# Attention and FFN on eight cores: the scores of half the heads as three products of rounded parts

## Chip, cores and metric

The kernel runs on the 8 cores of one Trainium2 chip. Each core does 2 of the 16 batch entries by itself; nothing is exchanged between cores. The metric is the device time of the slowest core in microseconds (us). Before the change it is 111.94 us, the median of three runs (111.58 to 112.13).

## The reference

A layer with a cross attention and a low-rank FFN, all in fp32, on x and ctx of 16 x 64 x 512:

```python
x = x + attention(layernorm(x), ctx)    # 32 query heads, 8 key/value heads (groups), D = 128, RoPE
x = x + ffn(layernorm(x))
# attention: q = x @ Wq (512 x 4096), k = ctx @ Wk, v = ctx @ Wv (512 x 1024 each), then per head
scores = (q @ k.T) / sqrt(128);  scores = where(mask == 0, -1e9, scores)
out = softmax(scores) @ v;  ... @ Wo    # Wo is 4096 x 512
# ffn: H = (x @ U1) @ V1 + b1; gate, up = halves of H; ((silu(gate) * up) @ U2) @ V2 + b2
```

Four query heads share one key/value head; they are a group. There are eight groups, 0 to 7.

## The kernel before, in words

Each core has P = 128 rows: 2 entries of 64 rows. A group's projection (`q`, g) is a product of 128 x 512 rows with 512 x 512 weights, in 4 chunks of the contraction. A unit of weights (k, v or q of a group, or the part of Wo that belongs to group g, called `o`) is 1 MB and comes by one DMA into one of six slots of `raw`.

**Rounded parts.** TensorE takes fp32 operands in two passes. To avoid them, most weight chunks are split: ScalarE writes the rounded part `wh` (type fp32r), VectorE writes the rest `wl = raw - wh`, also rounded. With the other operand split in the same way (`xh`, `xl`; `ch`, `cl`; `oh`, `ol`), a product is h·h + h·l + l·h: three rounded products in place of one fp32 product. `SPLIT` says how many of a unit's four chunks are done so; the others stay fp32 (`raw,xf`, `raw,cf`). `PIECES` lists the splits, two chunks each, in the order of their units. The tables `HIGH_*` and `LOW_*` say how many of them ScalarE and VectorE do at each place of each stage.

**Stages.** Every engine has its own queue, written out by hand, and semaphores tie them together. Stage s (0 to 7) on TensorE (lines 694 to 713): the scores of group s (`scores`, line 618), the transposition of the probabilities of s - 1, the first half of the projection of q of s + 2, the transposition of the rotated queries of s + 1 into the PSUM bank TQ (`transpose_rows`, line 604), the second half of the projection, `BEFORE[s]` chunks of the output product (`output`, into the bank YB), the attention product of s - 1 (`attend`), `AFTER[s]` more output chunks. In stage 1 the projections of keys and values of groups 4 to 7 stand in between. Behind stage 7 come the column sums of U1 (line 668), the rest of the output chunks (`DRAIN`), the last output unit in two halves of 256 columns, and the FFN.

VectorE in stage s (lines 516 to 529): `mask_scores(s)` (mask and maximum, lines 501 and 503), `LOW_A[s]` splits, the reciprocal of the sums, `LOW_B[s]` splits, the RoPE products of q of s + 2 (`rope_products`, two instructions from the projection's bank), the lower part of the heads' outputs of s - 1 (`o_lower`), `LOW_C[s]` splits. ScalarE in stage s (lines 374 to 389): splits, the copy of the transposed probabilities, `exp(s)`, the copy of the transposed queries of s + 1 out of TQ into `qT` (`queries`, line 341), splits, `o_high(s - 1)`, splits. GpSimd adds the two RoPE products (`rot`) and divides by the sums.

**Scores before.** Queries and keys lie transposed and in fp32 in `qT` and `kT` (`keys`, line 322, scales them while copying). The scores of a group are four products, one for each pair of heads and entry. The weights are 128 x 128 queries, 64 columns of keys stream past:

```python
ins = nc.tensor.matmul(SB[:, c0:c0 + S],
                       qT[:, g % 2, b, 2 * p:2 * p + 2, :].rearrange("p h q -> p (h q)"),
                       kT[:, g, b * S:(b + 1) * S], start=True, stop=True)
```

The next group's transposition may overwrite TQ when ScalarE has copied from it (`tq_ok`).

Of the kernel before, what the change touches and what calls it, by code (L numbers as in the profile page):

```python
# [5 lines left out]
F32 = mybir.dt.float32  # L6
F32R = mybir.dt.float32r
I32 = mybir.dt.int32
U8 = mybir.dt.uint8
ALU = mybir.AluOpType  # L10
ACT = mybir.ActivationFunctionType
AX = mybir.AxisListType

P = 128
NCORES = 8
NB, S, E = 16, 64, 512
H, KVH, D = 32, 8, 128
GH = H // KVH
# [3 lines left out]
SCALE = float(D) ** -0.5  # L22
MASKED = -1e9

B = NB // NCORES
# [3 lines left out]
NG = KVH  # L29
# [23 lines left out]

START_HIGH = [2, 1, 1]
START_LOW = [1, 3]
HIGH_A = [1, 1, 0, 0, 0, 0, 0, 0]
HIGH_B = [1, 0, 1, 0, 0, 0, 0, 0]
HIGH_C = [2, 1, 1, 2, 0, 0, 1, 0]
HIGH_D = [2, 2, 2, 3, 3, 3, 3, 0]
LOW_A = [1, 1, 3, 2, 3, 2, 2, 1]  # L60
LOW_B = [1, 1, 1, 3, 0, 0, 1, 0]
LOW_C = [3, 0, 0, 0, 0, 0, 1, 3]
assert sum(START_HIGH + HIGH_A + HIGH_B + HIGH_C + HIGH_D) == len(PIECES)
assert sum(START_LOW + LOW_A + LOW_B + LOW_C) == len(PIECES)
NTH_PIECE = {piece: n for n, piece in enumerate(PIECES)}
# [1 line left out]
WARM_START = 12  # L67


BEFORE = [0, 0, 0, 2, 0, 0, 3, 3]  # L70
AFTER = [0, 0, 4, 2, 2, 3, 3, 2]
DRAIN = [1]
INNER = 3
OUTS = 3
# [4 lines left out]

ROPES = [("k", 0), ("q", 0), ("q", 1), ("k", 1), *(("q", _g) for _g in range(2, NG))]  # L80
NTH_ROPE = {u: n for n, u in enumerate(ROPES)}


def xattn_ffn(nc, t):
    es = ExitStack()
    with es:
        def sb(name, shape, dt=F32):
            return es.enter_context(nc.sbuf_tensor(name, shape, dt))
# [4 lines left out]
        def sem(name):  # L93
            return es.enter_context(nc.semaphore(name))
# [11 lines left out]
        wh, wl = sb("wh", [P, PARTS, MAXSPLIT, E], F32R), sb("wl", [P, PARTS, MAXSPLIT, E], F32R)  # L106

        t1, t2, rot = sb("t1", [P, 2, E]), sb("t2", [P, 2, E]), sb("rot", [P, 2, E])
        kT = sb("kT", [P, KVH, P])
        values_sb = sb("values", [P, KVH * D])  # L110
        qT = sb("qT", [P, 2, B, GH, S])
        mask_raw = y[:, 0:2 * B * S].bitcast(I32)
        mask8 = sb("mask8", [P, 2 * B * S], U8)

# [11 lines left out]
        b2b = sb("b2b", [P, E])  # L126
        hT = xf
        pr = sb("pr", [P, P])
        gated, acted = sb("gated", [P, INNER, P]), sb("acted", [P, INNER, P])
        zT = sb("zT", [P, P])  # L130

        ident = sb("ident", [P, P])
# [3 lines left out]
        ve, std, root, refine = (sb(n, [P, 1]) for n in ("ve", "std", "root", "refine"))  # L136
        ones = sb("ones", [P, P])

        diag, means, csum, rank = (v[:, i, 0:P] for v in (t1, t2) for i in range(2))
        warm = sb("warm", [P, 4])  # L140

        QB = [bank("QB0"), bank("QB1")]
        YB, TQ, TP, SB = (bank(n) for n in ("YB", "TQ", "TP", "SB"))
# [18 lines left out]
        hi_ok, lo_ok, projected_ok, output_ok = (sem(n) for n in ("hi_ok", "lo_ok", "projected_ok", "output_ok"))  # L162
        rope_mul, v_ok = sem("rope_mul"), sem("v_ok")
        rot_ok, tq_full, tq_ok, xf_ok, xl_ok = (sem(n) for n in ("rot_ok", "tq_full", "tq_ok", "xf_ok", "xl_ok"))
        fill_ok, s_full = sem("fill_ok"), sem("s_full")
        sm_masked, sm_max, sm_exp, sm_inv, sm_ok = (
            sem(n) for n in ("sm_masked", "sm_max", "sm_exp", "sm_inv", "sm_ok"))
# [67 lines left out]
        def _(pool):  # L235
# [33 lines left out]
            for s in range(NG):  # L269
# [3 lines left out]
                if s + 2 < NG:  # L273
                    rotate(NTH_ROPE["q", s + 2])

# [6 lines left out]
        def _(act):  # L282
            act.dma_start(pos[:], t["pos"]).then_inc(pos_in, 16)

            def copy(dst, src):
                return nc.scalar.activation(dst, src, ACT.Copy)  # L286
# [27 lines left out]
            def tq():  # L314
                return TQ[:].rearrange("p (h q) -> p h q", h=GH)
# [5 lines left out]

            def keys(i):
                act.wait_ge(tq_full, NTH_ROPE["k", i] + 2)
                nc.scalar.activation(kT[:, i * GH:(i + 1) * GH, :], tq(), ACT.Copy, scale=SCALE).then_inc(tq_ok, 1)

            def values(i):
                act.wait_ge(*multiplied(("v", i)))
# [13 lines left out]
            def queries(g):  # L341
                act.wait_ge(tq_full, NTH_ROPE["q", g] + 2)
                if g >= 2:
                    act.wait_ge(s_full, g - 1)
                copy(qT[:, g % 2].rearrange("p b h q -> p h b q"),
                     TQ[:].rearrange("p (h b q) -> p h b q", h=GH, b=B)).then_inc(tq_ok, 1)

            def exp(g):
# [25 lines left out]
            for s in range(NG):  # L374
                high(HIGH_A[s])
                if s == 1:
# [3 lines left out]
                exp(s)  # L380
                high(HIGH_B[s])
                if s + 1 < NG:
                    queries(s + 1)
                high(HIGH_C[s])
                if s >= 1:
                    o_high(s - 1)
                high(HIGH_D[s])
                if s == 1:
# [27 lines left out]
        def _(dve):  # L416
# [34 lines left out]
            def low(n):  # L451

                for u, a in split[:n]:
                    b = min(a + 2, SPLIT[u])
                    dve.wait_ge(hi_ok, NTH_PIECE[u, a] + 1)
                    tt(wl[:, pslot(u), a:b], raw[:, slot(u), a:b], wh[:, pslot(u), a:b].bitcast(F32),
                       ALU.subtract).then_inc(lo_ok, 1)
                del split[:n]
# [4 lines left out]
            def rope_products(r):  # L463

                dve.wait_ge(*multiplied(ROPES[r]))
                if r == 0:
                    dve.wait_ge(rope_in, 16)
                if r >= 2:
                    dve.wait_ge(rot_ok, r - 1)
                q = projected(*ROPES[r])[:]  # L470
                tt(t1[:, r % 2].rearrange("p (h d) -> p h d", h=GH), q.rearrange("p (h d) -> p h d", h=GH), cos, ALU.mult)

                tt(t2[:, r % 2].rearrange("p (h t d) -> p h t d", h=GH, t=2),
                   q.rearrange("p (h t d) -> p h t d", h=GH, t=2)[:, :, ::-1, :], sin, ALU.mult).then_inc(rope_mul, 1)

            def rows_lower():
                dve.wait_ge(tq_ok, 1)
                tt(xl[:], TQ[:].rearrange("p (c q) -> p c q", c=EC), xh[:].bitcast(F32), ALU.subtract).then_inc(xl_ok, 1)

            dve.wait_ge(ch_ok, 1)  # L480
            tt(cl[:], cf[:], ch[:].bitcast(F32), ALU.subtract).then_inc(cl_ok, 1)
            dve.wait_ge(x_in, 16)
# [6 lines left out]
            low(START_LOW[0])  # L489
            rope_products(0)  # L490
            rope_products(1)
            low(START_LOW[1])

            def mask_scores(g):
                if g == 0:
# [20 lines left out]
            for s in range(NG):  # L516
                mask_scores(s)
                if s == 0:
                    rope_products(2)
                low(LOW_A[s])  # L520
                if s == 0:
                    rope_products(3)
                sums(s)
                low(LOW_B[s])
                if s + 2 < NG:
                    rope_products(NTH_ROPE["q", s + 2])
                if s >= 1:
                    o_lower(s - 1)
                low(LOW_C[s])
            o_lower(NG - 1)  # L530
# [35 lines left out]
        def _(pe):  # L566
# [22 lines left out]
            def project(u, steps=range(CHUNKS)):  # L589
                kind, i = u  # L590

                if kind == "v" and i == 1:
                    pe.wait_ge(rope_mul, NTH_ROPE["k", 1] + 1)
                elif kind == "k" and i == 1 or kind == "q" and i >= 2:
                    pe.wait_ge(rope_mul, NTH_ROPE[kind, i - (1 if kind == "k" else 2)] + 1)
                if kind == "q":
# [7 lines left out]
            def transpose_rows(src, fill):  # L604

                if fill >= 1:
                    pe.wait_ge(tq_ok, fill)
                if fill == 1:
                    pe.wait_ge(xl_ok, 1)
                for c in range(GH):  # L610
                    ins = nc.tensor.transpose(TQ[:, c * P:(c + 1) * P], src[:, c * P:(c + 1) * P], ident[:])  # L611
                return ins
# [5 lines left out]
            def scores(g):  # L618
                pe.wait_ge(tq_ok, NTH_ROPE["q", g] + 2)
                if g >= 1:  # L620
                    pe.wait_ge(sm_masked, g)
                for p in range(2):
                    for b in range(B):
                        c0 = (p * B + b) * S
                        ins = nc.tensor.matmul(SB[:, c0:c0 + S],  # L625
                                               qT[:, g % 2, b, 2 * p:2 * p + 2, :].rearrange("p h q -> p (h q)"),
                                               kT[:, g, b * S:(b + 1) * S], start=True, stop=True)
                ins.then_inc(s_full, 1)

            def transpose_probs(g):  # L630
# [63 lines left out]
            for s in range(NG):  # L694
# [13 lines left out]
                if s + 2 < NG:  # L708
                    project(("q", s + 2), range(2, CHUNKS))
                outputs(BEFORE[s])  # L710
                if s >= 1:
                    attend(s - 1)
                outputs(AFTER[s])
            column_sums()
# [7 lines left out]


            pe.wait_ge(tq_ok, 1 + len(ROPES))
            for i, half in enumerate((TQ, TP)):
                pe.wait_ge(y_ok, i + 2)
                for c in range(2):
                    ins = nc.tensor.transpose(half[:, c * P:(c + 1) * P], y[:, (2 * i + c) * P:(2 * i + c + 1) * P],
                                              ident[:])
                ins.then_inc(hT_full, 1)  # L730
# [20 lines left out]
            for c in range(CH):  # L751
                r = rows(c)
                if c >= INNER:
                    pe.wait_ge(silu_ok, c - INNER + 1)
                nc.tensor.matmul(GATE[c % INNER][0:r, 0:P], v1[:, c * P:c * P + r], pr[:], start=True,  # L755
                                 stop=True).then_inc(gate_full, 1)
                if c >= INNER:
                    pe.wait_ge(act_ok, c - INNER + 1)
                nc.tensor.matmul(UPB[c % INNER][0:r, 0:P], v1[:, INTER + c * P:INTER + c * P + r], pr[:], start=True,  # L759
                                 stop=True).then_inc(up_full, 1)  # L760
# [68 lines left out]
```

## Time and profile before

| | |
|---|---|
| median of three runs | 111.94 us (111.58 to 112.13) |
| profiled execution, its own time | 111.95 us |
| its span, first to last instruction, on the slowest core | 110.1 us (the cores: 108.2 to 110.1) |
| TensorE products busy | 99.5 us (90%), 508 records |
| TensorE weight loads busy | 73.6 us (67%), 508 records |
| VectorE busy | 76.1 us (69%) |
| ScalarE busy | 68.1 us (62%) |
| GpSimd busy | 28.8 us (26%) |
| moved by DMA | 25.02 MB, mean 227 GB/s |

The page gives one execution on its slowest core. Busy time is the share of the span in which an engine has an instruction under way. Products on TensorE are pipelined, so their records overlap; a record's length is not what it costs in a stream, the distance from start to start is. An fp32 product leaves two records, a rounded one leaves one. The forms give fp32r inputs as f32. PEld is the loading of weights, which may lie beside the product before. The chain of waits follows the work that ended last back from the end: each piece is what released the next, or the instruction ahead on the same engine.

### The profile page before, as it was taken

How to read it: one execution, taken by the hardware profiler on the slowest of the kernel's cores; microseconds unless marked ns; L12 is line 12 of the kernel's file. 1: busy time of each engine (PE TensorE's matmuls, PEld its weight loads, DVE VectorE, ACT ScalarE, POOL GpSimd, SP SyncE). 2: the span in 40 equal slices, each digit the busy share in tenths (PEclk: the TensorE clock that was granted, in tenths of full speed). 3: DMA queues.
4: the chain of work that ended last, by engine and by line, in shares of the span. 5: the costliest groups of instructions: out<-in, count | busy, mean ns of one | idle time of the engine just before them, and what ended most of it. 6: DMA issues, size and time to landing. Idle time of an engine off the chain costs nothing.

```text
span 110.1 us, 1556 instructions; the slowest of 8 cores (108.2 to 110.1 us)
## 1 busy us (share of the span) xinstructions
PE 99.5 (90%) x508; PEld 73.6 (67%) x508; DVE 76.1 (69%) x125; ACT 68.1 (62%) x154; POOL 28.8 (26%) x28
## 2 busy tenths in 40 slices
PE   6966969899979999999999999999999998399980
PEld 6922515276547776778867688696868697299950
DVE  0048028718997989998999999849877947633521
ACT  5026061346877599999969699699972623644510
POOL 3030004750498306155144051512301000300000
PEclk9999999999999999999999999999999999967999
DMA  1799999999999999999999998059998600000002
GB/s 25 206 245 316 320 332 327 348 306 330 327 348 345 315 327 315 318 348 336 333 301 295 324 303 241 12 155 268 197 314 282 220 3 0 0 9 0 0 0 95
DMA packets 6615, 25.02 MB, mean 227 GB/s; under 512 B 1104, under 2 KB 1584, under 8 KB 4432
## 3 DMA queue, kind: packets, MB, share of 16 engines
q1 hardware_dynamic: 6416, 24.80, 72.1%
q0 software_dynamic: 48, 0.13, 0.3%
q8 instruction: 4, 0.07, 0.2%
q10 hardware_dynamic: 144, 0.00, 0.1%
q14 instruction: 3, 0.02, 0.1%
HBM read 24.67 MB, written 0.26 MB: 226 GB/s over the span
## 4 chain that ended last, share of the span: by engine, by line
PE 64%; DMA 11%; SPq 9%; DVE 7%; POOL 2%; issue 2%; ACT 2%; DVEq 0%
PE YB L584 22%; PE QB L584 17%; DMA raw<-wk_d 11%; SPq L218 8%; PE SB L625 6%; PE OB L648 5%; PE TQ L611 4%; PE QB L755 2%; PE OB L748 2%; POOL rot L252 2%; PE TP L635 2%; DVE wl L418 2%; DVE t L418 1%; DVE y L418 1%; PE OB L759 1%
## 5 line engine op out<-in xcount | busy, mean ns | idle before, releaser
L418 DVE TENSOR_TENSOR wl<-raw,wh 128x1024 fp32r<-128x1024 f32 (+1 forms) x33 | 38.4, 1198 | 4.1 <-ACT wh L286 4.1
L286 ACT ACTIVATE wh<-raw 128x1024 fp32r<-128x1024 f32 (+1 forms) x33 | 31.8, 1001 | 8.0 <-DMA raw<-first_d 4.2
L252 POOL TENSOR_TENSOR rot<-t 128x512 f32<-128x512 f32 x10 | 15.2, 1520 | 12.9 <-DVE t L418 12.9
L262 POOL TENSOR_TENSOR probs<-probs,rinv 128x256 f32<-128x256 f32 x8 | 9.0, 1121 | 26.8 <-DVE rinv L508 26.8
L584 PE MATMUL YB<-wh,oh 128*128 128x512 f32 x28 | 12.1, 431 | 0.0
L418 DVE TENSOR_TENSOR t<-QB,rope 128x512 f32<-128x512 f32 x16 | 10.2, 682 | 1.5 <-PE QB L584 1.4
L355 ACT ACTIVATE probs<-sm,rmax 128x64 f32<-128x64 f32 x32 | 10.8, 341 | 0.7 <-DVE rmax L503 0.5
L584 PE MATMUL QB<-wh,xh 128*128 128x512 f32 x24 | 11.1, 462 | 0.0
L584 PE MATMUL YB<-wh,ol 128*128 128x512 f32 x28 | 11.1, 396 | 0.0
L584 PE MATMUL YB<-wl,oh 128*128 128x512 f32 x28 | 11.1, 395 | 0.0
L584 PE MATMUL QB<-raw,xf 128*128 128x512 f32 x16 | 8.1, 613 | 1.6 <-DMA raw<-first_d 1.6
L584 PE MATMUL QB<-wh,xl 128*128 128x512 f32 x24 | 9.5, 396 | 0.0
L584 PE MATMUL QB<-wl,xh 128*128 128x512 f32 x24 | 9.4, 392 | 0.0
L625 PEld LDWEIGHTS SB<-kT,qT 128*128 128x128 f32 x64 | 8.2, 191 | 1.6 <-ACT qT L286 1.1
L625 PE MATMUL SB<-kT,qT 128*128 128x64 f32 x64 | 8.2, 271 | 0.0
L584 PE MATMUL YB<-raw,cf 128*128 128x512 f32 x12 | 6.0, 608 | 1.9 <-DMA raw<-first_d 1.9
L286 ACT ACTIVATE oh<-OB 128x512 fp32r<-128x512 f32 x8 | 4.8, 595 | 4.5 <-PE OB L648 4.5
L584 PEld LDWEIGHTS YB<-wh,oh 128*128 128x128 f32 x28 | 5.3, 188 | 3.1 <-issue 2.0
L611 PEld LDWEIGHTS TQ<-ident,rot 128*128 128x128 f32 x40 | 4.7, 140 | 3.3 <-POOL rot L252 1.9
L611 PE MATMUL TQ<-ident,rot 128*128 128x128 f32 x40 | 6.1, 276 | 0.8 <-POOL rot L252 0.8
L418 DVE TENSOR_TENSOR ol<-OB,oh 128x512 fp32r<-128x512 f32 x8 | 5.5, 688 | 0.9 <-ACT oh L286 0.9
L355 ACT ACTIVATION_READ_ACCUMULATOR probs<-sm,rmax 128x1 f32 x32 | 6.1, 191 | 0.0
(114 smaller groups left out, 169.1 us busy)
## 6 DMA issues: line engine op xcount, KB each, us to landing
raw<-wo_d SPq DMA_DIRECT2D x8, 1024.0 KB, 8.5
raw<-wq_d SPq DMA_DIRECT2D x6, 1024.0 KB, 15.1
raw<-first_d SPq DMA_DIRECT2D x16, 256.0 KB, 8.4
v<-v_d SPq DMA_DIRECT2D x1, 1376.0 KB, 12.0
raw<-wk_d SPq DMA_DIRECT2D x1, 1024.0 KB, 12.2
raw<-wv_d SPq DMA_DIRECT2D x1, 1024.0 KB, 17.3
u<-u_d SPq DMA_DIRECT2D x1, 640.0 KB, 12.6
cf<-ctxT_d SPq DMA_DIRECT2D x1, 256.0 KB, 4.7
```

What stands on the lines that cost most here:

```text
L218: sp.dma_start(raw[:, n, c:c + GRAIN], t["first"][n, c // GRAIN]).then_inc(chunk_in[n][c // GRAIN], 16)
L252: nc.gpsimd.tensor_tensor(rot[:, r % 2], t1[:, r % 2], t2[:, r % 2], ALU.add).then_inc(rot_ok, 1)
L262: nc.gpsimd.tensor_tensor(columns(g), columns(g), per_row(rinv, g), ALU.mult).then_inc(sm_ok, 1)
L286: return nc.scalar.activation(dst, src, ACT.Copy)
L355: ins = nc.scalar.activation(probs[:, g % 2, c], sm[:, c], ACT.Exp, bias=rmax[:, g % 2, n:n + 1], accum_out=rsum[:, g % 2, n:n + 1])
L418: return nc.vector.tensor_tensor(o, a, b, op)
L584: ins = nc.tensor.matmul(dst[:, cols], a, b, start=first and i == 0 and j == 0, stop=last and i == CHUNKS - 1 and j == len(pairs) - 1)
L611: ins = nc.tensor.transpose(TQ[:, c * P:(c + 1) * P], src[:, c * P:(c + 1) * P], ident[:])
L625: ins = nc.tensor.matmul(SB[:, c0:c0 + S], qT[:, g % 2, b, 2 * p:2 * p + 2, :].rearrange("p h q -> p (h q)"), kT[:, g, b * S:(b + 1) * S], ...
L635: ins = nc.tensor.transpose(TP[:, p * P:(p + 1) * P], probs[:, g % 2, p * P:(p + 1) * P], ident[:])
L648: ins = nc.tensor.matmul(OB[:, b, 0:GH * S], values_sb[r, head], pT[r, g % 2], start=True, stop=True)
L748: nc.tensor.matmul(ZB[:, 0:P], u2[0:r, c, :], acted[0:r, c % INNER], start=c == 0, stop=c == CH - 1).then_inc(z_used, 1)
```

## The change

For groups 4 to 7 queries and keys are split too. ScalarE writes the rounded part (`qTh`, `kTh`) in place of the fp32 copy. VectorE, from TQ, writes the rest (`qTl`, `kTl`): `keys_lower(1)` in stage 1 behind `LOW_A`, `queries_lower(s + 1)` in each of the stages 3 to 6 behind the RoPE products of q of s + 2. Scores of such a group are twelve rounded products in place of four fp32 products, and they wait for a new semaphore, `tq_low`. The next transposition into TQ waits for it too. Groups 0 to 3 stay as they were (`keys_lower(0)`, and `queries_lower` of 0 to 3, do nothing). `gated` and `acted` of the FFN now lie in `t1` and `t2`, which frees their space. The tables of the splits and of the output chunks are laid out anew; their sums are the same. The diff, cut to its core:

```diff
-HIGH_A = [1, 1, 0, 0, 0, 0, 0, 0]
-HIGH_B = [1, 0, 1, 0, 0, 0, 0, 0]
-HIGH_C = [2, 1, 1, 2, 0, 0, 1, 0]
-HIGH_D = [2, 2, 2, 3, 3, 3, 3, 0]
+HIGH_A = [1, 1, 1, 0, 0, 0, 0, 1]
+HIGH_B = [1, 1, 1, 0, 0, 0, 0, 0]
+HIGH_C = [2, 2, 1, 2, 0, 0, 1, 0]
+HIGH_D = [0, 1, 3, 3, 3, 3, 1, 0]
 LOW_A = [1, 1, 3, 2, 3, 2, 2, 1]
-LOW_B = [1, 1, 1, 3, 0, 0, 1, 0]
-LOW_C = [3, 0, 0, 0, 0, 0, 1, 3]
+LOW_B = [1, 3, 1, 1, 0, 0, 1, 0]
+LOW_C = [1, 0, 0, 1, 1, 0, 1, 3]
...
-BEFORE = [0, 0, 0, 2, 0, 0, 3, 3]
-AFTER = [0, 0, 4, 2, 2, 3, 3, 2]
+BEFORE = [0, 0, 0, 2, 0, 1, 3, 2]
+AFTER = [0, 0, 4, 2, 3, 2, 3, 2]
...
+ROUNDED_FROM = 4
...
-        kT = sb("kT", [P, KVH, P])
+        kT = sb("kT", [P, ROUNDED_FROM, P])
+        kTh, kTl = (sb(n, [P, KVH - ROUNDED_FROM, P], F32R) for n in ("kTh", "kTl"))
...
+        qTh, qTl = (sb(n, [P, 2, B, GH, S], F32R) for n in ("qTh", "qTl"))
...
+            def keys_lower(i):
+                if rounded(("k", i)):
+                    dve.wait_ge(tq_ok, NTH_ROPE["k", i] + 2)
+                    c = slice(i * GH - ROUNDED_FROM, (i + 1) * GH - ROUNDED_FROM)
+                    nc.vector.scalar_tensor_tensor(kTl[:, c, :], TQ[:].rearrange("p (h q) -> p h q", h=GH), SCALE,
+                                                   kTh[:, c, :].bitcast(F32), ALU.mult,
+                                                   ALU.subtract).then_inc(tq_low, 1)
+
+            def queries_lower(g):
+                if rounded(("q", g)):
+                    dve.wait_ge(tq_ok, NTH_ROPE["q", g] + 2)
+                    tt(qTl[:, g % 2].rearrange("p b h q -> p h b q"),
+                       TQ[:].rearrange("p (h b q) -> p h b q", h=GH, b=B),
+                       qTh[:, g % 2].rearrange("p b h q -> p h b q").bitcast(F32), ALU.subtract).then_inc(tq_low, 1)
...
                 low(LOW_A[s])
+                if s == 1:
+                    keys_lower(1)
...
                 if s + 2 < NG:
                     rope_products(NTH_ROPE["q", s + 2])
+                if s + 1 < NG:
+                    queries_lower(s + 1)
                 if s >= 1:
                     o_lower(s - 1)
...
+                if fill >= 2 and rounded(ROPES[fill - 2]):
+                    pe.wait_ge(tq_low, NTH_ROUNDED[ROPES[fill - 2]] + 1)
...
+                if rounded(("q", g)):
+                    pe.wait_ge(tq_low, NTH_ROUNDED["q", g] + 1)
...
+                        if rounded(("q", g)):
+                            pairs = [(q(qTh), k(kTh)), (q(qTh), k(kTl)), (q(qTl), k(kTh))]
+                        else:
+                            pairs = [(q(qT), kT[:, g, b * S:(b + 1) * S])]
+                        for j, (x1, x2) in enumerate(pairs):
+                            ins = nc.tensor.matmul(SB[:, c0:c0 + S], x1, x2, start=j == 0, stop=j == len(pairs) - 1)
```

## Rows read from the trace of the kernel before

**Rows 1.** The page: busy us, share of the span, instructions; TensorE in 40 slices.

```profile
PE 99.5 (90%) x508; PEld 73.6 (67%) x508; DVE 76.1 (69%) x125; ACT 68.1 (62%) x154; POOL 28.8 (26%) x28
...
PE   6966969899979999999999999999999998399980
```

**Rows 2.** Stretches of core 1: length, busy us and instructions of each engine, granted clock.

```profile
58.10:64.80 6.70, 6.70 (x37) 4.88 (x35) 6.67 (x11) 5.66 (x15) 1.89 (x2) 1.00 1.00 304
64.80:72.00 7.20, 7.20 (x40) 5.62 (x39) 6.13 (x10) 6.18 (x16) 3.21 (x3) 1.00 0.51 151
72.00:78.60 6.60, 6.60 (x38) 5.16 (x37) 5.45 (x8) 6.33 (x16) 1.50 (x1) 1.00 0.86 212
```

**Rows 3.** The chain that ended last: start us, us, engine, tile, line, records.

```profile
31.53 0.66 PE TQ L611 x4
...
58.29 0.84 PE SB L625 x8
...
64.96 0.84 PE SB L625 x8
...
72.17 0.84 PE SB L625 x8
...
73.68 2.11 PE YB L584 x9
...
84.11 0.89 PE SB L668 x8
...
88.85 2.86 PE QB L584 x24
```

**Rows 4.** Weight loads by line and shape: busy us, mean ns of one, idle before.

```profile
L625 PEld LDWEIGHTS SB<-kT,qT 128*128 128x128 f32 x64 | 8.2, 191 | 1.6 <-ACT qT L286 1.1
L584 PEld LDWEIGHTS YB<-wl,oh 128*128 128x128 f32 x28 | 5.3, 190 | 0.9
...
L584 PEld LDWEIGHTS YB<-wh,oh 128*128 128x128 f32 x28 | 5.3, 188 | 3.1 <-issue 2.0 <-DVE wl L418 0.3
L611 PEld LDWEIGHTS TQ<-ident,rot 128*128 128x128 f32 x40 | 4.7, 140 | 3.3 <-POOL rot L252 1.9 <-issue 0.8
...
L755 PEld LDWEIGHTS QB<-pr,v 128*96 128x96 f32 x2 | 0.3, 164 | 0.0
```

**Rows 5.** TensorE of core 3 in order of time: start us, us, idle before.

```profile
22.55 0.19 PEld L584 LDWEIGHTS QB<-wh,xh 128*128 128x128 f32 x1 [0.66 <-issue]
22.58 0.47 PE L584 MATMUL QB<-wh,xh 128*128 128x512 f32 x1 [0.45 <-DVE wl L418]
22.66 0.19 PEld L584 LDWEIGHTS QB<-wl,xh 128*128 128x128 f32 x1
```

**Rows 6.** VectorE's groups by line and shape.

```profile
L418 DVE TENSOR_TENSOR ol<-OB,oh 128x512 fp32r<-128x512 f32 x8 | 5.5, 688 | 0.9 <-ACT oh L286 0.9
```

**Rows 7.** VectorE of core 1 in order of time, stages 4 to 6.

```profile
60.38 3.49 DVE L418 TENSOR_TENSOR wl<-raw,wh 128x1024 fp32r<-128x1024 f32 x3
...
63.87 1.26 DVE L418 TENSOR_TENSOR t<-QB,rope 128x512 f32<-128x512 f32 x2
65.05 0.68 DVE L418 TENSOR_TENSOR ol<-OB,oh 128x512 fp32r<-128x512 f32 x1
65.91 0.46 DVE L501 COPY_PREDICATED sm<-mask,SB 128x256 f32<-128x256 uint8 x1 [0.18 <-PE SB L625]
...
66.73 1.22 DVE L418 TENSOR_TENSOR wl<-raw,wh 128x1024 fp32r<-128x1024 f32 x1
...
73.12 0.45 DVE L501 COPY_PREDICATED sm<-mask,SB 128x256 f32<-128x256 uint8 x1 [1.87 <-PE SB L625]
```

**Rows 8.** ScalarE of core 1 in order of time, stage 4.

```profile
61.85 0.58 ACT L286 ACTIVATE qT<-TQ 128x512 f32<-128x512 f32 x1
```

**Rows 9.** The cores: span and mean granted clock of TensorE.

```profile
core 1: 110.1 us, clock 0.985
...
core 3: 108.2 us, clock 0.999
```

More of the change, by code:

```diff
@@ L81, with rounded @@
 NTH_ROPE = {u: n for n, u in enumerate(ROPES)}
+ROUNDED_FROM = 4
+def rounded(u):
+    return GH * u[1] >= ROUNDED_FROM if u[0] == "k" else u[1] >= ROUNDED_FROM
+ROUNDED = [u for u in ROPES if rounded(u)]
+NTH_ROUNDED = {u: n for n, u in enumerate(ROUNDED)}
 def xattn_ffn(nc, t):
@@ L128, in xattn_ffn @@
         pr = sb("pr", [P, P])
-        gated, acted = sb("gated", [P, INNER, P]), sb("acted", [P, INNER, P])
         zT = sb("zT", [P, P])
@@ L137, in xattn_ffn @@
         ones = sb("ones", [P, P])
+        gated, acted = (v[:, 0, P:(1 + INNER) * P].rearrange("p (i q) -> p i q", i=INNER) for v in (t1, t2))
         diag, means, csum, rank = (v[:, i, 0:P] for v in (t1, t2) for i in range(2))
@@ L164, in xattn_ffn @@
         rot_ok, tq_full, tq_ok, xf_ok, xl_ok = (sem(n) for n in ("rot_ok", "tq_full", "tq_ok", "xf_ok", "xl_ok"))
+        tq_low = sem("tq_low")
         fill_ok, s_full = sem("fill_ok"), sem("s_full")
@@ L323, in keys @@
                 act.wait_ge(tq_full, NTH_ROPE["k", i] + 2)
-                nc.scalar.activation(kT[:, i * GH:(i + 1) * GH, :], tq(), ACT.Copy, scale=SCALE).then_inc(tq_ok, 1)
+                to = kTh[:, i * GH - ROUNDED_FROM:(i + 1) * GH - ROUNDED_FROM, :] if rounded(("k", i)) else \
+                    kT[:, i * GH:(i + 1) * GH, :]
+                nc.scalar.activation(to, tq(), ACT.Copy, scale=SCALE).then_inc(tq_ok, 1)
             def values(i):
@@ L344, in queries @@
                     act.wait_ge(s_full, g - 1)
-                copy(qT[:, g % 2].rearrange("p b h q -> p h b q"),
+                copy((qTh if rounded(("q", g)) else qT)[:, g % 2].rearrange("p b h q -> p h b q"),
                      TQ[:].rearrange("p (h b q) -> p h b q", h=GH, b=B)).then_inc(tq_ok, 1)
@@ L491, in _ @@
             rope_products(1)
+            keys_lower(0)
             low(START_LOW[1])
+            queries_lower(0)
             def mask_scores(g):
@@ L624, in scores, with q, k @@
                         c0 = (p * B + b) * S
-                        ins = nc.tensor.matmul(SB[:, c0:c0 + S],
-                                               qT[:, g % 2, b, 2 * p:2 * p + 2, :].rearrange("p h q -> p (h q)"),
-                                               kT[:, g, b * S:(b + 1) * S], start=True, stop=True)
+                        def q(v):
+                            return v[:, g % 2, b, 2 * p:2 * p + 2, :].rearrange("p h q -> p (h q)")
+                        def k(v):
+                            return v[:, g - ROUNDED_FROM, b * S:(b + 1) * S]
+                        if rounded(("q", g)):
[4 more added lines that the diff above has]
+                            ins = nc.tensor.matmul(SB[:, c0:c0 + S], x1, x2, start=j == 0, stop=j == len(pairs) - 1)
                 ins.then_inc(s_full, 1)
@@ L724, in _ @@
             pe.wait_ge(tq_ok, 1 + len(ROPES))
+            pe.wait_ge(tq_low, len(ROUNDED))
             for i, half in enumerate((TQ, TP)):
```

## The prediction

> **What bounds the kernel now.** I read the busy shares first: TensorE is busy 90% of the span, and its line of slices is all nines from about a quarter of the span to slice 33 [rows 1]. The table by stages says the same more sharply: in the three stretches that hold the scores of groups 4, 5 and 6 TensorE is busy 6.70 of 6.70, 7.20 of 7.20 and 6.60 of 6.60 us at a granted clock of 1.00 [rows 2]. VectorE comes second: 6.67 of 6.70 us in the first of them, then 6.13 and 5.45. Then the chain of waits: from 31.53, where a transposition takes over from GpSimd, to the last product of the outputs at 88.85, each piece of it is TensorE [rows 3] (the seven that I use, of some 60). So for these 57 us the end moves by what TensorE's own queue gains or loses, unless another engine makes it wait; the FFN behind it starts when the products end and is not touched.
>
> **What the change puts on TensorE.** A group's scores are four products, 128x128 weights (queries) by 64 columns (keys). In fp32 each takes two records with a load each: 64 records for eight groups [rows 4], eight a group, and a group takes 0.84 us of the chain [rows 3], 0.105 a record. After the change groups 4 to 7 have 4 x 3 = 12 one-pass records each. Everything hangs on what one costs.
>
> The trace has none with rounded operands and 64 columns, so I bound it. If only the columns counted: rounded products of 256 columns run 24 in 2.86 us [rows 3], 0.119 each; 64 columns are a quarter, 0.030. Twelve take 0.36, a group gains 0.48, four gain 1.9 us. If load and columns came one after the other: 0.11 (below) + 0.03 = 0.14, twelve take 1.68, and four groups lose 3.4 us.
>
> Three rows say where in between. (1) Eight fp32 records with 64 columns take 0.84 us, eight with 128 columns (the column sums) 0.89 [rows 3]: half the columns save almost nothing, so at 64 columns it is the load of the 128x128 weights that sets the pace, some 0.11 us. (2) The load's record is 191 ns for the fp32 scores, 188 to 190 for rounded weights, 164 for fp32 weights with 96 columns, 140 for a transposition [rows 4]: rounded weights load as slowly as fp32 ones, at (191 - 164)/32 = 0.84 ns a column, 108 ns for 128. (3) A rounded product that starts after TensorE has stood idle for 0.45 us: its load starts at 22.55, the next load at 22.66 [rows 5], so it held the loader for 0.11 us with nothing ahead of it.
>
> I therefore take the load as the price of each rounded product, 0.111 us (0.89/8), however few its columns. The first two products of a triple use the same weights (the rounded queries), but that saves no load: the output products use the same oh twice in a row, and there are 28 loads for the first and 28 for the second [rows 4]. So a group grows by four records, 4 x 0.111 = 0.445 us, and four groups by **1.78 us**.
>
> A rule of the Trainium skill speaks for the other end: "TensorE: Matmul & The Clock Gate", section "Weight-path perf modes", says in my words that weights are read several at a time when there are 128 of them and their type is not fp32, with four times as the theory. By it, if rounded fp32 counted as not fp32, the loads would vanish behind the columns and the sum would be the 1.9 us of gain above; rows 4 and 5 disagree, as 128 rounded weights load in 0.11 us. It is rival C below.
>
> **What it puts on VectorE and ScalarE.** ScalarE does the same copies into other tiles (rounded 128x512 output as in oh, so no new price). VectorE gets five instructions: the lower part of the keys of groups 4 to 7 (stage 1) and of the queries of groups 4, 5, 6, 7 (stages 3 to 6). The nearest row is the lower part of the heads, same shape, PSUM source, rounded result: 688 ns [rows 6], 0.60 from start to start; the keys' one, a form not in the trace, I take at the same (0.35 to 1.4 bounds it, and it lies beside other work). That is 3.0 us of VectorE, all covered if TensorE does not wait for it. What can wait: scores(g) now wait for the lower part of their queries, and the next transposition into TQ waits for it too. The lower part stands behind the rope products of the group after next, which wait for TensorE's projection; ahead of it in the stage are the mask, the maximum and the splits of wl. The tables move splits between stages, and the output products too (one chunk, 0.70 us of TensorE (2.11 for nine records, three chunks [rows 3]), goes from stage 7 to stage 4, and one within stage 5 from behind the attention to ahead of it): the sum over all stages stays.
>
> Stages 0 to 3 I walked by the same durations: ScalarE now copies the keys before the two pieces for which it waited, VectorE masks group 1 earlier, and TensorE, which had no gap there, gains nothing; the lower keys are done over a microsecond before their transposition bank is wanted. The tightest place is the second split of q3, just ahead of its product. I count 0, and up to 0.2 in the range.
>
> Scores(4): by the same walk through stage 3 VectorE ends the lower queries near 57.5; TensorE wants them at 58.29 [rows 3]. No wait.
>
> Scores(5): they started at 64.96 and start at 64.96 + 0.445 + 0.70 = 66.10. VectorE in stage 4: scores(4) run 0.445 longer, so the mask, which followed the start of the scores of group 5 by 65.91 - 64.96 = 0.95, now follows by 1.395: 58.29 + 1.395 = 59.69. From mask to first split 66.73 - 65.91 = 0.82: 60.51. Three splits and the reciprocal 63.87 - 60.38 = 3.49: 64.00. Rope products 65.05 - 63.87 = 1.18: 65.18. Lower queries 0.69: 65.87 [rows 7]. The queries' copy, behind exp at 61.85 and so near 62.5 [rows 8], is not last. With 0.05 for the signal and the first load 0.11 ahead of the product, TensorE is 0.1 us early at best and up to 0.1 late; I take 0.05.
>
> Stage 6: scores(6) start at 72.17 + 0.89 + 0.70 + 0.05 = 73.81. Its first two output chunks have their parts; the third is now the first of o4, whose split VectorE does behind the mask: 73.81 + 1.395 + 0.82 + 1.22 = 77.25. TensorE gets there at 73.81 + (73.68 - 72.17) + 0.445 + 1.40 = 77.17 and wants the load 0.11 sooner: 0.2 to 0.25 us late. Before, these three chunks were all of o3, split a stage earlier. VectorE had been idle 1.87 us ahead of the mask of group 6 [rows 7], but that idle time lies ahead of the scores and can't be used here. Scores(7) and the outputs behind them find their parts 0.5 us or more ahead.
>
> **Sum.** 1.78 + 0.05 + 0.22 = 2.05 us. The profiled execution took 111.95 us (span 110.1), the median is 111.94: **114.0 us**. The slowest core is one with a clock of 0.985 while others have 0.999 and end 1.9 us sooner [rows 9]; that difference arises behind 91.5 us, and I take it that one core will have it again.
>
> **Rivals.**
> A, the forecast: each rounded product costs its load. 113.3 to 114.8.
> B, VectorE becomes the bound. In the stretch from 58.1 it had 0.03 us left [rows 2] and gets 0.6 more a stage. If its splits run later than I walked, every lower part comes its own length too late: 4 x 0.6 = 2.4 on top of the 1.78, 116.1 us. Against: TensorE's own stages grow by 0.445, and one split leaves stage 4's first part.
> C, faster: rounded weights load faster than fp32 ones. It decides at the place of the scores alone: below 0.84/12 = 0.070 us a product the change gains. At the columns' pace the four groups gain 1.9 us, less 0.2 of the stalls: 110.2. With loads only as short as those of a transposition (51 ns less: 0.11 - 0.05 = 0.06) twelve take 0.72, four groups gain 0.5, and little is left of it: 111.6. For it: no row of this very form. Against: rows 4 and 5.
> D, the change doesn't do what it says on the loads: the second product of a triple keeps its weights. Eight loads as before, 4 x 4 x 0.03 = 0.5 at most from the columns, less if they hide: 112.0 to 112.4. Against: 28 loads beside 28.
>
> **Chances.** A 0.66, B 0.15, C 0.09, D 0.05, something between D and A (a product at 0.085 or so) 0.05. Half a per cent is about what a measurement of this kernel can tell: 111.4 to 112.5 is no change. Slower: A, B and the between, 0.86; same: D and the third of C near 111.6, 0.08; faster: the rest of C, 0.06. The range from 112.7 to 115.7 leaves out C, D and the far half of B.
>
> **What would show it.** In the changed trace: 48 records for the scores of groups 4 to 7 and 48 loads with a distance near 0.11 us and records near 190 ns; in the chain 1.28 us for each of these scores in place of 0.84; outputs that end 2 us later than 91.5. Rival B would show as a wait of the scores' loads, or of a transposition, for VectorE. A wait of a YB product for wl near 77 us would bear out the third term. I am wrong if the distance of the loads is 0.06 or less, or if one load in three is missing.

## The result: 2.1% slower

The changed kernel takes 1.0214 times as long as the kernel before (95% interval 1.0148 to 1.0281): on 111.87 us, the median of before, that is 2.4 us more, 1.7 to 3.1. The interval lies above 1 and holds 1.02, so the loss is sure, but not that it is more than 2%. Two executions took 114.59 and 114.38 us; those in which one die shows a lower granted clock than the other (two here, 124.4 and 124.6 us with cores at 0.82) are left out of all whole times and ratios in this text. The execution of 114.59 us is the profiled one, 2.64 us over the profiled execution of before. Both were forecast, the direction and, within the interval, the size (114.0, 2.05 us more).

Page of the changed kernel (core 1, whose span is that of core 0, 112.8 us), first rows: busy us and records of each engine, and TensorE in slices. As against [rows 1], TensorE has 16 records more, as expected (12 for 8, in four groups), and VectorE five instructions:

```profile
PE 101.3 (90%) x524; PEld 75.1 (67%) x524; DVE 79.3 (70%) x130; ACT 68.2 (60%) x154; POOL 28.3 (25%) x28
...
PE   6949969899799799999999999999999998499980
```

A new notch to seven stands in the fourteenth slice, 36.7 to 39.5 us. The chain of waits of the slowest core, core 0 (start us, us, what, records), the answer to [rows 3]:

```profile
33.05 0.85 PE SB L677 x8
...
36.75 1.43 DVE wl L433
38.18 0.14 issue
38.31 1.63 PE QB L620 x6
...
58.58 1.26 PE SB L677 x12
59.84 0.27 PE TP L685 x2
...
66.43 1.32 PE SB L677 x12
...
74.16 1.27 PE SB L677 x12
...
76.44 1.14 DVE wl L433
77.58 0.14 issue
77.72 0.94 PE YB L620 x3
...
81.59 1.26 PE SB L677 x12
...
86.75 0.89 PE SB L718 x8
...
91.49 2.86 PE QB L620 x24
```

A group of scores is 1.26 us in place of 0.84. And VectorE stands in a chain that was TensorE alone: once in stage 6 (77.58), once in stage 1 (38.18). The second is on cores 0 and 1 only; in the chain of core 5 TensorE goes through stage 1 without it:

```profile
33.39 0.84 PE SB L677 x8
34.23 0.22 PE TP L685 x2
34.45 0.54 PE TQ L649 x4
34.99 2.96 PE YB L620 x11
37.95 1.37 PE QB L620 x6
```

Taking the distance from one group's scores to the next (and from group 7 to the column sums) as a stage's length makes every kernel comparable. TensorE's granted clock is 1.00 (its 2.4 GHz level) in these stages on the cores used, and the cores of an execution with that clock agree within 0.06 us, but for stages 4 and 5 of the two kernels with the shortest scores (one product, bf16 parts), where the two together took up to 0.4 and 1.0 us more on some cores. Each number is a difference of two starts in a chain of waits; 78.71, the start of group 7 in the kernel before, is from the chain of [rows 3].

| | stage 4 | 5 | 6 | 7 | sum | over before |
|---|---|---|---|---|---|---|
| before | 6.67 | 7.21 | 6.54 | 5.40 | 25.82 | |
| changed | 7.85 | 7.73 | 7.43 | 5.16 | 28.17 | +2.35 |
| scores in fp32, new tables | 7.38 | 7.20 | 7.01 | 4.68 | 26.27 | +0.45 |
| one product of three | 6.95 | 6.97 | 6.50 | 4.27 | 24.69 | -1.13 |
| first o4 chunk later | 7.85 | 7.73 | 7.00 | 5.16 | 27.74 | +1.92 |
| two products joined | 7.40 | 7.30 | 6.98 | 4.71 | 26.39 | +0.57 |
| bf16 parts | 6.94 | 6.78 | 6.53 | 4.25 | 24.50 | -1.32 |
| bf16 parts, tables mended | 6.93 | 6.77 | 6.26 | 4.24 | 24.20 | -1.62 |

One output chunk of 0.70 us moved from stage 7 to stage 4, which is why 4 is longer and 7 shorter in all but the first row. So 2.35 of the 2.64 us between the two profiled executions arise in stages 4 to 7. The rest is stage 1, which took 9.34 us in place of 8.52, and the start: group 1's scores began at 33.05, 0.52 us earlier than on core 1 of the kernel before.

### The profile page after: what moved, and what is told of

Same layout as the page of the kernel before. It is cut to its first block, busy times and chain, and to the rows that moved or that the text cites. A ratio compares the mean times of both kernels' runs of the same rounds, so it can differ in the third digit from the quotient of the medians.

```text
span 112.8 us, 1593 instructions; the slowest of 8 cores (110.1 to 112.8 us)
## 1 busy us (share of the span) xinstructions
PE 101.3 (90%) x524; PEld 75.1 (67%) x524; DVE 79.3 (70%) x130; ACT 68.2 (60%) x154; POOL 28.3 (25%) x28
## 4 chain that ended last, share of the span: by engine, by line
PE 60%; DVE 12%; DMA 11%; SPq 9%; issue 2%; POOL 2%; ACT 2%; DVEq 0%
PE YB L620 18%; PE QB L620 17%; DMA raw<-wk_d 11%; SPq L231 8%; PE SB L677 7%; PE OB L698 4%; DVE wl L433 4%; PE TQ L649 3%; PE OB L799 2%; DVE t L433 2%; PE QB L806 2%; POOL rot L265 2%; PE TP L685 1%; DVE sm L533 1%; PE OB L810 1%
## 5 line engine op out<-in xcount | busy, mean ns | idle before, releaser
L433 DVE TENSOR_TENSOR wl<-raw,wh 128x1024 fp32r<-128x1024 f32 (+1 forms) x33 | 39.1, 1212 | 4.6 <-ACT wh L299 4.5
L275 POOL TENSOR_TENSOR probs<-probs,rinv 128x256 f32<-128x256 f32 x8 | 8.5, 1059 | 29.0 <-DVE rinv L540 29.0
L370 ACT ACTIVATE probs<-sm,rmax 128x64 f32<-128x64 f32 x32 | 10.7, 338 | 1.4 <-DVE rmax L535 1.1
L433 DVE TENSOR_TENSOR t<-QB,rope 128x512 f32<-128x512 f32 x16 | 10.2, 680 | 0.8 <-PE QB L620 0.7
L620 PEld LDWEIGHTS QB<-wh,xh 128*128 128x128 f32 x24 | 4.5, 189 | 2.7 <-issue 2.2
L620 PEld LDWEIGHTS YB<-wh,ol 128*128 128x128 f32 x28 | 5.3, 188 | 1.2
L533 DVE COPY_PREDICATED sm<-mask,SB 128x256 f32<-128x256 uint8 x8 | 3.6, 446 | 3.5 <-PE SB L677 3.5
```

The lines of the kernel that those rows point to most:

```text
L275: nc.gpsimd.tensor_tensor(columns(g), columns(g), per_row(rinv, g), ALU.mult).then_inc(sm_ok, 1)
L370: ins = nc.scalar.activation(probs[:, g % 2, c], sm[:, c], ACT.Exp, bias=rmax[:, g % 2, n:n + 1], accum_out=rsum[:, g % 2, n:n + 1])
L433: return nc.vector.tensor_tensor(o, a, b, op)
L533: nc.vector.copy_predicated(sm[:], mask8[:], SB[:, 0:2 * B * S]).then_inc(sm_masked, 1)
L620: ins = nc.tensor.matmul(dst[:, cols], a, b, start=first and i == 0 and j == 0, stop=last and i == CHUNKS - 1 and j == len(pairs) - 1)
```

## The experiments

Theory L: each product pays its weight load, so a group's time follows the number of its records, and the wait in stage 6 is a separate term. Rival V: the five steps on VectorE and the waits for them make the loss. Rival T: the new tables do.

**Scores in fp32, all else as in the changed kernel.** The lower parts and their waits go too.

```diff
-ROUNDED_FROM = 4
+ROUNDED_FROM = 8
...
```

> The changed kernel with the scores of groups 4 to 7 in fp32 again and without the lower parts and their waits; the new tables stay. Theory L (each product pays its weight load, about 0.111 us): the four score groups fall back from 1.26 to 0.84 and the transposition behind them from 0.27 to 0.22, 4 x 0.47 = 1.9 us less than the changed kernel; the wait for a split in stage 6 (0.42) stays, as the mask and the outputs both start 0.45 earlier: 112.4 us. Rival V (the five steps on VectorE and the waits for them make the loss): all of it goes, 111.9, and the wait in stage 6 goes too. Rival T (the new tables make the loss): 114.3 stays.

Stages 4 to 7 fell by 28.17 - 26.27 = 1.90 us, as L says, and the wait in stage 6 stayed. Core 1, stage 6, in the chain of waits:

```profile
73.53 0.85 PE SB L677 x8
...
75.39 1.14 DVE wl L433
76.53 0.14 issue
76.66 0.94 PE YB L620 x3
```

V expected that wait to go, T that nothing would change: both fall for this part. T keeps the 0.45, nearly all of it that wait (0.43, by the run with the later chunk). Whether the 1.90 us lie in the products or in the steps on VectorE this run can't tell, as it takes both away; the next ones can. The whole time doesn't serve here: the two of its executions that count lie 1.5 us apart (112.44 and 113.93).

**One product of three.** The two corrections are left out; VectorE still computes the lower parts and TensorE still waits for them.

```diff
-pairs = [(q(qTh), k(kTh)), (q(qTh), k(kTl)), (q(qTl), k(kTh))]
+pairs = [(q(qTh), k(kTh))]
```

> The changed kernel with only the product of the two rounded parts in groups 4 to 7 (4 records a group in place of 12); the two corrections are left out, the lower parts are still computed and waited for. Theory L: 8 records x 0.111 less in each of four groups, 3.55 us: 110.8 us, a score group in the chain near 0.4. Rivals V and T: the loss is not in the products, so 114.3 less at most the 0.03 us of columns of each of 32 records, 113.4.

0.9905 times the kernel before (0.985 to 0.996), 111.05 us where 110.8 was expected. A group with four records takes 0.37 us in the chain of core 2; once, in group 5, it is 0.55, as VectorE ends the lower queries at 64.70 and the first load of the scores starts at 64.81:

```profile
57.95 0.37 PE SB L677 x4
...
64.90 0.55 PE SB L677 x4
```

Eight records fewer in four groups are worth 28.17 - 24.69 = 3.48 us, 0.109 a record (3.59 and 0.112 on core 3, where no group of scores waits so long). All steps on VectorE were still there, so V can't hold the loss.

**The first chunk of o4 later.**

```diff
-BEFORE = [0, 0, 0, 2, 0, 1, 3, 2]
-AFTER = [0, 0, 4, 2, 3, 2, 3, 2]
+BEFORE = [0, 0, 0, 2, 0, 1, 2, 2]
+AFTER = [0, 0, 4, 2, 3, 2, 4, 2]
```

> The changed kernel with one output chunk of stage 6, the first of o4, behind the attention product in place of ahead of it (2 and 4 chunks in place of 3 and 3). Theory L with the stage 6 wait as its own term: stage 6 falls from 7.43 to 7.01 us, the whole by 0.42: 113.9. Rival V: VectorE is the bound, so TensorE waits at the next place instead and the time stays at 114.3.

Stage 6 fell by 0.43, nothing came back in stage 7, and VectorE is gone from the chain there (core 2):

```profile
73.70 1.26 PE SB L677 x12
74.96 0.27 PE TP L685 x2
75.23 0.44 PE TQ L649 x4
75.67 1.40 PE YB L620 x6
77.07 0.63 PE OB L698 x4
77.71 3.00 PE YB L620 x12
```

The whole took 114.28 and 114.29 us where 113.9 was expected, in a series in which the kernel before had a median of 112.5 and not 111.9; that is too coarse for 0.4 us, the stage is not.

**The same parts in bf16.** The same 12 records and the same steps, another type of the four tiles.

```diff
-kTh, kTl = (sb(n, [P, KVH - ROUNDED_FROM, P], F32R) for n in ("kTh", "kTl"))
-qTh, qTl = (sb(n, [P, 2, B, GH, S], F32R) for n in ("qTh", "qTl"))
+kTh, kTl = (sb(n, [P, KVH - ROUNDED_FROM, P], BF16) for n in ("kTh", "kTl"))
+qTh, qTl = (sb(n, [P, 2, B, GH, S], BF16) for n in ("qTh", "qTl"))
...
```

> The changed kernel with the upper and lower parts of queries and keys of groups 4 to 7 stored as bf16 in place of fp32r; the same 12 records a group, the same steps on VectorE. Theory L says only that the load sets the price: if bf16 weights load as slowly as the 0.111 us of the trace, 114.3 stays; if they load in less, each group gains 12 times the difference, down to the columns' 0.03 us a product, 12 x 0.08 x 4 = 3.9 less, 110.4. The Trainium skill (TensorE: Matmul & The Clock Gate, section Weight-path perf modes) says that 128 weights of a type other than fp32 are read several at a time, which would bring it near that end. Rivals V and T: 114.3 whatever the type.

0.9876 times the kernel before (0.981 to 0.994). Twelve products now take 0.36 us where four fp32 ones took 0.84. Products in order of time, and the loads by shape, on core 3:

```profile
57.95 0.19 PE L678 MATMUL SB<-kTh,qTl 128*128 128x64 bf16 x1
57.98 0.19 PE L678 MATMUL SB<-kTh,qTh 128*128 128x64 bf16 x1
```

```profile
L678 PEld LDWEIGHTS SB<-kT,qT 128*128 128x128 f32 x32 | 4.0, 191 | 1.3 <-ACT qT L300 0.8 <-issue 0.3
L678 PEld LDWEIGHTS SB<-kTh,qTl 128*128 128x128 bf16 x16 | 1.4, 98 | 0.0
```

The products start every 0.03 us, the pace of 64 columns that the prediction had as its lower end, and a load's record is 98 ns for 191. On core 6 of the profiled execution stage 4 took 7.9 us: ScalarE waited there 0.85 and 1.04 us for weights from the DMA, ahead of the copy of the probabilities, and TensorE then 0.33 us for that copy and 0.41 us for the lower queries.

**Tables mended on top of that.** The o4 chunk as above; a split of ScalarE out of stage 3; and stage 1 the other way round:

```diff
-HIGH_C = [2, 2, 1, 2, 0, 0, 1, 0]
-HIGH_D = [0, 1, 3, 3, 3, 3, 1, 0]
+HIGH_C = [2, 2, 1, 2, 1, 0, 1, 0]
+HIGH_D = [0, 1, 3, 2, 3, 3, 1, 0]
...
-LOW_B = [1, 3, 1, 1, 0, 0, 1, 0]
-LOW_C = [1, 0, 0, 1, 1, 0, 1, 3]
+LOW_B = [1, 2, 1, 1, 0, 0, 1, 0]
+LOW_C = [2, 0, 0, 1, 1, 0, 1, 3]
...
-                low(LOW_A[s])
                 if s == 1:
                     keys_lower(1)
+                low(LOW_A[s])
```

> The bf16 parts of the run before, and three places of the tables mended: the first chunk of o4 behind the attention product of stage 6; the first split of q3 ahead of the mask of group 1, and the lower keys ahead of its second split; the split of o3 (ScalarE) out of stage 3 into stage 4, behind the copy of the queries. Theory L: stages 4 to 7 take 24.5 - 0.43 = 24.1 us on every core, against 25.8 before, and stage 1 stays at 8.5 on cores whose keys came late: 110.1 us. If the DMA is the bound by now, the stages come back at other places and the time stays near 111.

0.9861 (0.977 to 0.995). Stages 4 to 7 took 24.2 us on every core; but stage 1 missed. From the first record of one group's scores to that of the next, it was 9.2 us on seven cores and 10.2 on the eighth, not 8.5: with a split of 1.4 us ahead of the mask, the lower keys and the second split came later, and TensorE waited for that split at 39.52 (core 0):

```profile
37.78 0.60 DVE kTl L500
38.38 1.14 DVE wl L434
39.52 0.14 issue
39.66 1.62 PE QB L621 x6
```

So the order of the changed kernel is the better one there. Late weights cost time in both: the core with 10.2 us is core 5, on which ScalarE waited 1.59 us for the weights of v1, and core 0 of the changed kernel took 9.4 by the same measure, with a wait of 1.42.

**That order again, the rest kept.**

```diff
-LOW_B = [1, 2, 1, 1, 0, 0, 1, 0]
-LOW_C = [2, 0, 0, 1, 1, 0, 1, 3]
+LOW_B = [1, 3, 1, 1, 0, 0, 1, 0]
+LOW_C = [1, 0, 0, 1, 1, 0, 1, 3]
...
-                if s == 1:
-                    keys_lower(1)
                 low(LOW_A[s])
+                if s == 1:
+                    keys_lower(1)
```

> The kernel with bf16 parts and mended tables, with stage 1 back in the order of the changed kernel: the run before had lengthened stages 1 and 2 on every core (9.2 and 8.35 us in place of 8.5 and 8.18), which gave back 0.85 of its gain. Theory L: stages 4 to 7 stay at 24.2 us against 25.8, stages 1 to 3 as in the kernel before: 111.9 - 1.6 = 110.3, or up to 0.9 more on cores whose weights come late in stage 1. If the faster scores only bring out the DMA, stage 3 or 4 grows by that and the time is 111 or more.

By the same measure stage 1 was back at 8.5 to 8.8 and stage 2 at 8.18 on the six cores of the profiled execution with a granted clock of 0.98 or more, and stages 4 to 7 stayed at 24.2. The whole: 0.9901 times the kernel before (0.985 to 0.995), 110.7 us where 110.3 was expected. The interval holds the 1.6 us of the stages at its lower end; where the other half microsecond stays, or whether it does, is not settled. This run, the one before and the plain bf16 parts can't be told apart by their ratios (0.986 to 0.990); all three intervals lie below 1, so each beats the kernel before, by less than 2% as measured, and with it the changed one.

**The old tables with the new products.** All tables as in the kernel before, for example:

```diff
-LOW_B = [1, 3, 1, 1, 0, 0, 1, 0]
-LOW_C = [1, 0, 0, 1, 1, 0, 1, 3]
+LOW_B = [1, 1, 1, 3, 0, 0, 1, 0]
+LOW_C = [3, 0, 0, 0, 0, 0, 1, 3]
```

> The changed kernel (rounded parts in fp32r) with all tables of the kernel before. What the new tables hide is to be seen: VectorE then does three splits ahead of the RoPE products of q5 in stage 3, so the lower queries of group 4 are ready near 59.7 and scores(4) wait about 1.5 us; scores(5) wait about 0.6, as there is a chunk less ahead of them; no wait for o4 in stage 6. Theory L: 4 x 0.47 + 1.5 + 0.6 = 4.0 over the kernel before, 115.9. Rival T (the new tables make the loss): 112 to 113.

119.34 us in its one execution: worse than L had it, by more than three microseconds. The waits that I had named are there. In the chain of core 1 scores(4) stand behind the lower queries:

```profile
60.44 0.61 DVE qTl L433
61.05 0.14 issue
61.19 1.51 PE SB L677 x12
```

From the scores of group 3 to those of group 4 it is 61.19 - 51.78 = 9.41 us in place of 7.92 (58.58 - 50.66 in the changed kernel): 1.5 us, as expected. Stages 3 to 7 together took 4.3 us more than in the kernel before on this core, where L had 4.0. What I had left out is stage 1: the lower keys now stand behind three splits, the next transposition waits for them, and the stage took 10.7 us or more on every core in place of 8.5. The new tables thus cost their 0.45 us and save more than they cost: without them VectorE's new steps would cost several microseconds. V is right in that, and only there.

**Two products joined.** The two products with the same weights become one of 128 columns; its second half is not added in, so the correction by the lower keys is left out.

```diff
-pairs = [(q(qTh), k(kTh)), (q(qTh), k(kTl)), (q(qTl), k(kTh))]
...
+both = kThl[:, :, g - ROUNDED_FROM, b * S:(b + 1) * S]    # 2 x 64 columns
+nc.tensor.matmul(SB[:, 2 * c0:2 * c0 + 2 * S]..., q(qTh), both, start=True, stop=False)
+ins = nc.tensor.matmul(SB[:, 2 * c0:2 * c0 + S], q(qTl), kTh[...], start=False, stop=True)
```

> The changed kernel with the two products that share their weights (rounded queries with rounded and lower keys) joined into one of 128 columns into two halves of the bank; the second half is not added in, so the correction by the lower keys is left out. 8 records a group, as many columns as with 12. Theory L: the price is the load and not the column or the step, so a group takes 8 x 0.105 to 0.111, 0.84 to 0.89, and stage 5 falls from 7.73 to 7.25; the whole 4 x 0.42 less, 112.6. If the columns or the products' sums set the price, the group stays near 1.26 and the time at 114.3.

113.03 us in its one execution where 112.6 was expected; stage 5 is 7.30 us, expected 7.25. In the chain of core 3 a joined product and the one behind it (lines 677 and 678) follow each other:

```profile
66.41 0.14 PE SB L677
66.55 0.08 PE SB L678
66.63 0.14 PE SB L677
```

A pair takes 0.22 us, two loads of 0.11, with 192 columns as before it took 0.33 with three loads. The columns are the same and the time fell with the loads, so it is not the column that is paid. The products fell with the loads, from 12 to 8, which leaves a rival: a fixed time of 0.11 us for each rounded product, whatever its load. The rows speak against it, as the product of 64 columns is followed by the next one after 0.08 us, while the loads keep their distance (core 3 again):

```profile
66.22 0.19 PEld L677 LDWEIGHTS SB<-kThl,qTh 128*128 128x128 f32 x1
66.33 0.19 PEld L678 LDWEIGHTS SB<-kThl,qTl 128*128 128x128 f32 x1
66.44 0.19 PEld L677 LDWEIGHTS SB<-kThl,qTh 128*128 128x128 f32 x1
```

## Where the prediction was right and where not, step by step

**The price of a rounded product**, forecast at its load, 0.111 us. The loads of group 5 in the changed kernel, core 0 (start us, us):

```profile
66.77 0.19 PEld L677 LDWEIGHTS SB<-kTh,qTl 128*128 128x128 f32 x1
66.88 0.19 PEld L677 LDWEIGHTS SB<-kTh,qTh 128*128 128x128 f32 x1
67.00 0.19 PEld L677 LDWEIGHTS SB<-kTl,qTh 128*128 128x128 f32 x1
```

They start 0.11 us apart, and the second product of a triple (66.88, then 67.00) loads its weights, the same ones, anew; with that rival D falls, and C with the distance. [Rows 5], a load on an idle TensorE, had told the price of a form that the trace didn't have.

The rule of the Trainium skill that the prediction weighed ("TensorE: Matmul & The Clock Gate", section "Weight-path perf modes": 128 weights of a type other than fp32 are read several at a time) agrees with these runs for bf16, 0.03 us a product, and not for rounded fp32, which loads like fp32, 0.11. The factor of four that the prediction names beside it stands in that section of the Trainium skill as the theory for fp8.

**The group.** Forecast +0.445 for four records, measured 1.26 - 0.84 = 0.42. What I had not seen: the transposition behind the scores goes from 0.22 or 0.23 to 0.27. The prediction gave each product its load and nothing to what follows. In the kernel before the transposition's load starts 0.11 us ahead of its product (65.52 and 65.63 on core 1), in the changed one both start at 67.58 (core 0), so that the load stands partly open. Why it starts later there is not shown. Four times 0.42 and 0.04 to 0.05 are 1.84 to 1.88, forecast 1.78.

**Scores(5) wait for VectorE**, forecast 0.05. On VectorE of core 0 the lower queries of group 5 start at 65.42 and take 0.68. The scores follow at 66.43 and take 1.32 in place of 1.26: 0.06.

**The wait in stage 6** had the right place and cause, and half its size: 0.2 to 0.25 forecast, 0.43 measured when it was taken away. The failed part is the term's size. TensorE, core 0, in order of time:

```profile
76.90 0.40 PE L620 MATMUL YB<-wl,oh 128*128 128x512 f32 x1
77.14 0.39 PE L620 MATMUL YB<-wh,ol 128*128 128x512 f32 x1
77.72 0.47 PE L620 MATMUL YB<-wh,oh 128*128 128x512 f32 x1 [0.19 <-DVE wl L433]
78.03 0.40 PE L620 MATMUL YB<-wl,oh 128*128 128x512 f32 x1
```

The first product of o4 starts 0.58 us behind the one ahead of it in place of 0.23, so 0.35 late, and the next one 0.31 behind it, another 0.08. The chain shows 0.14 from the split to the product, where I had 0.16 for the signal and the load. Two things were short. The split ended at 77.58 and TensorE could have gone on at 77.14 + 0.23 = 77.37, so it was 0.21 late, while the prediction's sum has 77.25 - 77.17 = 0.08: that sum took TensorE's arrival from a chain of waits, in which the products ahead last to the end of their records, and the next product starts 0.16 before that end (77.14 + 0.39 = 77.53). And the 0.08 of the product behind it was not counted.

**Stage 1**, counted at 0 and up to 0.2: this step failed on two of eight cores. On cores 0 and 1, the slowest of the profiled execution, the weights of v1 came late, VectorE's queue moved back, and TensorE stood idle for 0.84 us until the first split of q3, which the new table had put behind the mask of group 1, was ready. ScalarE and TensorE of core 0:

```profile
31.12 1.06 ACT L299 ACTIVATE wh<-raw 128x1024 fp32r<-128x1024 f32 x1 [1.42 <-DMA raw<-wv_d]
...
38.31 0.47 PE L620 MATMUL QB<-wh,xh 128*128 128x512 f32 x1 [0.84 <-DVE wl L433]
```

I had walked the stage with one core's times, on which the split is in time, and named its second split as the tightest, not the first; a place so near to its limit must be walked with the latest DMA of any core. How often it counts isn't settled: in the profiled executions of the other kernels with this stage 1 it lengthened the stage by half a microsecond or more on none to two of the cores.

**Rivals.** B is excluded by the run with one product: all steps on VectorE there, and no loss. C would have been right for bf16, with stages 4 to 7 shorter by 1.32 us.

So the sum of 2.05 us stands against 2.35 in the stages: 0.1 from the group with its open load, 0.2 from the wait in stage 6. That the whole came out as near as 2.4 us is in part luck: on the slowest core the 0.82 us of stage 1, put at nothing, were made up for the most part by a start 0.52 us earlier, which the forecast doesn't have. The slowest cores are again two with a granted clock of 0.985, as the prediction assumed.

## What to carry to other kernels

A product with few columns costs its weight load, so count the loads: three rounded products are cheaper than one fp32 product only where the columns hide the loads. With 512 columns they are: six rounded records take 1.39 us (68.02 in the chain of the changed kernel), and with three of them replaced by one fp32 product 1.55 (60.11). With 64 columns three cost 0.32 and one fp32 product 0.21 (1.26/4 and 0.84/4). There, look at the type of the weights, as bf16 parts took the same twelve products from 1.26 to 0.36 us; what the shorter parts cost in accuracy is not measured here. And a table laid out to cover new work on a second engine is walked place by place, with the slowest core's times, as each place without slack costs its lateness and the refilling of the stream.

## What the runs showed of the hardware

Rounded fp32 weights (fp32r), 128 x 128, load in 0.11 us, as fp32 weights do (changed kernel: loads 0.11 apart, records of 0.19); bf16 weights load so much faster that products of 64 columns run every 0.03 us (run with bf16 parts). In these kernels each product comes with a load of its own, also where the weights are those of the product before. A product that waits for VectorE on an otherwise full stream costs about 0.2 us beyond its lateness: 0.14 from the end of VectorE's step to the product and 0.08 in the product behind it (stage 6 of the changed kernel).
